# A transformer tower: q and k of a head in one strip of 32 partitions, with k permuted to the front on VectorE

## What was changed

The weights are laid out so that a strip of 32 partitions holds q of a head in rows 0 to 15 and k of the same head in rows 16 to 31. Three chunks are projected instead of six. ScalarE takes each chunk out of PSUM twice: once with a scale that is 1 on the first 16 rows of a strip and 0 on the others (q), once with the reverse (k at the back, with -1 put into row 0). VectorE then rotates every strip by 16 partitions with `stream_shuffle`, which brings k to rows 0 to 15 and the -1 to row 16; it no longer evicts q and k itself. The v projection uses banks 1 and 2 instead of 0 and 1, the waits follow, and the merged order is another one.

```diff
-ORDER = "AAFFFFAFFFFAFFFAFAAFAAFAFFFFAFFFAFFAFFAAFAFAAFAAFAFAFAFAFFAAAFFFAFAFFAFFAAAAAFAFAFAFAFAAFAAAFAAFAFAFAFAFAAFAF"
+ORDER = "AAFFFFFFAAFAAAAAFAFAFFAFAFAAFFAFFFAAFAFFAFAFAFAFAFFAFAAFFFFAAFFFAFFAAAAAFFAFAFFAFAFAAAFFFAFAAFAAFAFAFAFAFAAFAF"
...
+K_ROWS = list(range(D, SR)) + list(range(D))
-        QK = 2 * C
+QK = C
...
# ScalarE
                 elif step == "qk":
-                    dst, c, bk, n = ((q, 0, 2, 0), (q, 2, 0, 2), (k, 1, 2, 4))[i]
-                    act.wait_ge(qk_done, count(qk_done, g, QK * L + n + 1))
-                    act.activation(dst[:, c, :], A[:, bk, :], ACT.Identity,
-                                   bias=qkb[L][:, n:n + 1]).then_inc(qk_act, 1)
+                    src = A[:, (2, 3, 0)[i], :]
+                    act.wait_ge(qk_done, count(qk_done, g, C * L + i + 1))
+                    if i == 0 and any_yet(st_done, g, T * L):
+                        act.wait_ge(st_done, count(st_done, g, T * L))
+                    act.activation(q[:, i, :], src, ACT.Identity, bias=qb[L][:, i:i + 1],
+                                   scale=front[:, 0:1]).then_inc(q_out, 1)
+                    if any_yet(k_out, g, C * (L - 1) + i + 1):
+                        act.wait_ge(k_out, count(k_out, g, C * (L - 1) + i + 1))
+                    act.activation(kback[:, i, :], src, ACT.Identity, bias=kb[L][:, i:i + 1],
+                                   scale=back[:, 0:1]).then_inc(kback_out, 1)
...
# VectorE
                 elif step == "qk":
-                    dst, c, bk, n = ((q, 1, 3, 1), (k, 0, 1, 3), (k, 2, 3, 5))[i]
-                    dve.wait_ge(qk_done, count(qk_done, g, QK * L + n + 1))
-                    dve.tensor_scalar(dst[:, c, :], A[:, bk, :], qkb[L][:, n:n + 1], None, ALU.add).then_inc(qk_dve, 1)
+                    if i == 0 and any_yet(st_done, g, T * L):
+                        dve.wait_ge(st_done, count(st_done, g, T * L))
+                    dve.wait_ge(kback_out, count(kback_out, g, C * L + i + 1))
+                    apart(dve, g)
+                    dve.stream_shuffle(k[:, i, :], kback[:, i, :], K_ROWS).then_inc(k_out, 1)
...
# TensorE
-                    elif i == 2:
-                        pe.wait_ge(qk_act, count(qk_act, g, C * L + 1))
-                    weights_first(A[:, (2, 0, 2)[i], :], wqk[L], 2 * i * P, P, xa).then_inc(qk_done, 1)
-                    if i == 2:
-                        pe.wait_ge(qk_dve, count(qk_dve, g, C * L + 1))
-                    weights_first(A[:, (3, 1, 3)[i], :], wqk[L], (2 * i + 1) * P, P, xa).then_inc(qk_done, 1)
+                    weights_first(A[:, (2, 3, 0)[i], :], wqk[L], i * P, P, xa).then_inc(qk_done, 1)
                 elif step == "v":
-                    if i == 0:
-                        pe.wait_ge(qk_act, count(qk_act, g, C * L + 2))
-                    else:
-                        pe.wait_ge(qk_dve, count(qk_dve, g, C * L + 2))
-                    tokens_first(A[:, i, 0:E], xa, 2 * i, wv[L], 0, E)
-                    tokens_first(A[:, i, E:2 * E], xa, 2 * i + 1, wv[L], 0, E).then_inc(v_done, 1)
+                    if i == 1:
+                        pe.wait_ge(kback_out, count(kback_out, g, C * L + 1))
+                    tokens_first(A[:, 1 + i, 0:E], xa, 2 * i, wv[L], 0, E)
+                    tokens_first(A[:, 1 + i, E:2 * E], xa, 2 * i + 1, wv[L], 0, E).then_inc(v_done, 1)
                 elif step == "peak":
...
-                            pe.wait_ge(qk_act, count(qk_act, g, C * L + 3))
-                            pe.wait_ge(qk_dve, count(qk_dve, g, C * L + 3))
+                            pe.wait_ge(k_out, count(k_out, g, C * (L + 1)))
                             pe.wait_ge(v_out, count(v_out, g, 2 * L + 2))
```

More of the change, by code:

```diff
@@ L67, in merged_order @@
     return order
-ORDER = "AAFFFFAFFFFAFFFAFAAFAAFAFFFFAFFFAFFAFFAAFAFAAFAAFAFAFAFAFFAAAFFFAFAFFAFFAAAAAFAFAFAFAFAAFAAAFAAFAFAFAFAFAAFAF"
+ORDER = "AAFFFFFFAAFAAAAAFAFAFFAFAFAAFFAFFFAAFAFFAFAFAFAFAFFAFAAFFFFAAFFFAFFAAAAAFFAFAFFAFAFAAFFFAFAAFAAFAFAFAFAFAAFAF"
 def tower(nc, x_ids, W, qk_w, v_w, qk_b, v_b, out_w, out_b, ln1_g, ln1_b, mlp_w1, mlp_b1, mlp_w2, mlp_b2,
@@ L126, in tower @@
         qkb = [sb(f"qkb{L}", [P, QK]) for L in range(2)]
+        qb = [sb(f"qb{L}", [P, C]) for L in range(2)]
+        kb = [sb(f"kb{L}", [P, C]) for L in range(2)]
         b1 = sb("b1", [P, NB, MH])
@@ L138, in tower @@
         ident = sb("ident", [P, P])
-        minus = sb("minus", [P, J])
+        first = sb("first", [P, J])
+        front = sb("front", [P, J])
+        back = sb("back", [P, 1])
         before = sb("before", [P, NEXP, NEXP])
@@ L152, in tower @@
         k = sb("k", [P, C, N])
+        kback = sb("kback", [P, C, N])
         val = sb("val", [P, T, H, SR])
@@ L212, in tower @@
         att_lo = sem("att_lo", 8)
-        qk_done = sem("qk_done", 2 * QK)
-        qk_act = sem("qk_act", QK)
-        qk_dve = sem("qk_dve", QK)
+        qk_done = sem("qk_done", 2 * C)
+        q_out = sem("q_out", 2 * C)
+        kback_out = sem("kback_out", 2 * C)
+        k_out = sem("k_out", 2 * C)
         v_done = sem("v_done", 4)
@@ L388, in _ @@
             const(pool.memset(ident[:, :], 0.0), False)
-            const(pool.memset(minus[:, :], 0.0), False)
+            const(pool.memset(first[:, :], 0.0), False)
+            const(pool.memset(front[:, :], 1.0), False)
             const(pool.memset(before[:, :, :], 1.0), False)
@@ L401, in _ @@
                                      base=-1, pattern=[[1, NEXP], [-1, NEXP]], channel_multiplier=0))
-            const(pool.affine_select(out=minus[:, :], in_=minus[:, :], compare_op=ALU.not_equal, fill=-1.0,
-                                     base=-D, pattern=[[-SR, J]], channel_multiplier=1))
+            const(pool.affine_select(out=first[:, :], in_=first[:, :], compare_op=ALU.not_equal, fill=-1.0,
+                                     base=0, pattern=[[-SR, J]], channel_multiplier=1))
+            const(pool.affine_select(out=front[:, :], in_=front[:, :], compare_op=ALU.is_ge, fill=0.0,
+                                     base=0, pattern=[[-SR, J]], channel_multiplier=1))
+            const(pool.affine_select(out=front[:, :], in_=front[:, :], compare_op=ALU.is_ge, fill=0.0,
+                                     base=D - 1, pattern=[[SR, J]], channel_multiplier=-1))
             pool.memset(a_ve[:, :], 0.0).then_inc(const_ready, 1)
@@ L567, in _ @@
                 link(dve.tensor_tensor(out=gb[:, :], in0=src[:, 32:32 + NEXP], in1=gb[:, :], op=ALU.add))
-            link(dve.tensor_reduce(minus[:, 0:1], minus[:, :], AX.X, ALU.add))
+            link(dve.tensor_reduce(first[:, 0:1], first[:, :], AX.X, ALU.add))
+            link(dve.tensor_reduce(front[:, 0:1], front[:, :], AX.X, ALU.add))
+            link(dve.tensor_scalar(back[:, :], front[:, 0:1], -1.0, 1.0, ALU.mult, ALU.add))
             for L in range(2):
-                link(dve.tensor_scalar(qkb[L][:, C:QK], qkb[L][:, C:QK], minus[:, 0:1], None, ALU.add))
+                link(dve.tensor_scalar(qb[L][:, :], qkb[L][:, :], front[:, 0:1], None, ALU.mult))
+                link(dve.tensor_scalar(kb[L][:, :], qkb[L][:, :], back[:, 0:1], first[:, 0:1], ALU.mult, ALU.add))
             e2 = r1[:, :, :].rearrange("p t n -> p (t n)")
@@ L646, in attention @@
                     dve.tensor_tensor(out=val[:, 2 * i:2 * i + 2, :, 0:D],
-                                      in0=A[:, i, 0:2 * E].rearrange("p (t h d) -> p t h d", t=2, h=H),
+                                      in0=A[:, 1 + i, 0:2 * E].rearrange("p (t h d) -> p t h d", t=2, h=H),
                                       in1=heads(vb[L][:, :]).unsqueeze(1).to_broadcast([P, 2, H, D]),
@@ L998, in strips @@
     def strips(a):
-        out = np.zeros(a.shape[:-1] + (2 * H, SR), a.dtype)
-        out[..., 0:D] = a[..., 0:2 * E].reshape(a.shape[:-1] + (2 * H, D))
-        return out.reshape(a.shape[:-1] + (2 * H * SR,))
+        both = a[..., 0:2 * E].reshape(a.shape[:-1] + (2, H, D))
+        return np.moveaxis(both, -3, -2).reshape(a.shape[:-1] + (2 * E,))
     w = [i["L0_attn_w_qkv"], i["L0_ffn_in_w"].T]
```

## The program it belongs to

```python
h = tok(x, W)                                   # table lookup, id 0 gives zeros
h = h + attn(_layernorm(h), w_qkv, b_qkv, w_out, b_out)
h = h + ffn(_layernorm(h), ...)

# both attentions, per sequence and head:
qkv = x @ w_qkv + b_qkv                         # q, k, v: 12 heads of 16 each
attn = softmax(q @ k.T / sqrt(16))
out = (attn @ v).reshape(...) @ w_out + b_out

# ffn: ln1, the second attention, then
x = x + gelu(x @ mlp_w1 + mlp_b1) @ mlp_w2 + mlp_b2
xm = ln2(x);  comb = top-2 softmax gates of xm @ gate_w.T + gate_b
x = x + sum_e comb[..., e] * (gelu(xm @ exp_w1[e] + exp_b1[e]) @ exp_w2[e] + exp_b2[e])
```

## Baseline

| | |
|---|---|
| time, median of 3 runs | 4779.26 us (4778.47 to 4786.93) |
| time of the profiled execution | 4785.65 us |
| its span | 4783.9 us, granted TensorE clock 0.976 |
| TensorE matmul busy | 4503.7 us (94%) |
| TensorE weight load busy | 3841.2 us (80%) |
| VectorE busy | 2182.4 us (46%) |
| ScalarE busy | 1903.2 us (40%) |
| GpSimd busy | 529.0 us (11%) |

### Its profile

The page is one execution under the profiler, slowest core; times in us unless marked ns, Lnnn a source line. Parts: engine busy times, 40 slices in busy tenths (PEclk is TensorE's granted clock), DMA queues, the critical chain, the costliest instruction groups (busy, mean ns, idle before and its releaser), DMA issues.

```text
span 4783.9 us, 100196 instructions
## 1 busy us (share of the span) xinstructions
PE 4503.7 (94%) x39744; PEld 3841.2 (80%) x39744; DVE 2182.4 (46%) x4908; ACT 1903.2 (40%) x2330; POOL 529.0 (11%) x536
## 2 busy tenths in 40 slices
PE   5799999999999999999999999999999999999998
PEld 4588888888888888888888888888888888878887
DVE  4444444444444444444444444444444444444441
ACT  0244343444443444443443443443443443433442
POOL 1101101101101011101011101011101011011000
PEclk8799999999999999999999999999999999999999
DMA  3000000000000000000000000000000000000000
GB/s 86 4 8 5 8 5 8 8 8 4 8 5 8 8 6 6 7 6 8 8 5 7 5 8 8 8 5 7 5 8 8 8 5 7 5 8 8 8 1 7
DMA packets 41083, 41.33 MB, mean 9 GB/s; under 512 B 12914, under 2 KB 36850, under 8 KB 40692
## 3 DMA queue, kind: packets, MB, share of 16 engines
q1 hardware_dynamic: 34548, 22.43, 1.7%
q0 software_dynamic: 6144, 12.59, 1.0%
HBM read 22.42 MB, written 12.58 MB: 7 GB/s over the span
## 4 chain that ended last, share of the span: by engine, by line
PE 77%; DVE 9%; issue 7%; ACT 3%; POOL 2%; DVEq 0%; SPq 0%; ACTq 0%; DMA 0%; POOLq 0%
PE db L969 18%; PE u L815 5%; PE att L880 5%; PE att L905 5%; PE ob L917 4%; PE u L818 4%; PE u L819 4%; PE u L817 4%; PE u L816 4%; DVE top L656 2%; PE att L815 2%; PE ob L923 2%; PE att L817 2%; PE att L818 2%; PE att L816 2%
## 5 line engine op out<-in xcount | busy, mean ns | idle before, releaser
L969 PE MATMUL db<-w,hid 128*128 128x192 f32 x7680 | 1370.7, 328 | 35.6 <-DVE xf L715 35.6
L512 ACT ACTIVATE hid<-u,b 128x512 f32<-128x512 f32 x960 | 657.6, 688 | 1607.7 <-PE u L819 1605.9
L969 PEld LDWEIGHTS db<-w,hid 128*128 128x128 f32 x7680 | 1235.1, 190 | 62.2 <-DVE xf L715 54.8
L656 DVE TENSOR_REDUCE top<-att 128x12 f32<-128x1536 f32 x256 | 450.3, 1759 | 306.9 <-PE att L880 306.9
L815 PE MATMUL u<-fa,w_hi 128*128 128x512 f32 x960 | 453.3, 472 | 60.0 <-issue 40.6
L484 ACT ACTIVATE prob<-att 128x1536 f32<-128x1536 f32 x256 | 371.7, 1452 | 236.7 <-PE att L905 235.7
L722 DVE SCALAR_TENSOR_TENSOR xf<-db,comb,xf 128x192 f32<-128x192 f32 x512 | 212.8, 416 | 546.8 <-PE db L969 546.8
L412 POOL TENSOR_SCALAR a_ve<-a_mv 128x4 f32<-128x4 f32 x96 | 22.0, 229 | 3413.7 <-DVE a_mv L589 3413.7
L819 PE MATMUL u<-fa,w_tail 128*128 128x512 f32 x960 | 391.4, 408 | 0.0
L818 PE MATMUL u<-fa,w_tail 128*128 128x512 f32 x960 | 391.3, 408 | 0.0
L817 PE MATMUL u<-fa,w_lo 128*128 128x512 f32 x960 | 391.1, 407 | 0.0
(11 more groups left out here) (181 smaller groups left out, 6983.9 us busy)
## 6 DMA issues: line engine op xcount, KB each, us to landing
out<-xf SPq DMA_DIRECT2D x128, 96.0 KB, 1.6
w<-in_exp_w SPq DMA_DIRECT2D x4, 576.0 KB, 10.2
emb<-in_table,idx POOLq DMA_INDIRECT x128, 2.6
hid<-in_exp_w SPq DMA_DIRECT2D x4, 384.0 KB, 4.7
hid<-in_exp_w SPq DMA_DIRECT2D x8, 192.0 KB, 4.2
hid<-in_qk_w SPq DMA_DIRECT2D x2, 384.0 KB, 4.6
hid<-in_qk_w SPq DMA_DIRECT2D x4, 192.0 KB, 5.0
w<-in_mlp_w SPq DMA_DIRECT2D x1, 576.0 KB, 7.6
```

What stands on the lines that cost most here:

```text
L512: act.activation(hid[:, b % 2, i, :], U[u % 2][:, :], ACT.Gelu, bias=b1[:, b, i:i + 1]).then_inc(gelu_done, 1)
L656: dve.tensor_reduce(top[:, i % 2, :, :].rearrange("p c (j r) -> p j c r", j=J)[:, :, :, D], A[:, :, 0:CW].rearrange("p j (c n) -> p j c n" ...
L969: mm = pe.matmul(dst, hid[:, b % 2, m, tok], w2[b][:, m, :], start=(b == 0 and m == 0), stop=(m == MH - 1))
```

## Measured

The edit saved 3.6% of the run time.

| | before | after |
|---|---|---|
| time, median | 4782.30 us (4 runs, 4778.47 to 4786.93) | 4612.32 us (4 runs, 4602.71 to 4615.58) |
| ratio | | 0.9641 (95% interval 0.9623 to 0.9659) |
| span of the profiled execution | 4783.9 us | 4613.8 us |
| TensorE matmul busy, instructions | 4503.7 us, 39744 | 4309.9 us, 38772 |
| TensorE without a matmul (span less busy) | 280.2 us | 303.9 us |

The account below looks back on a forecast made before the run. TensorE was taken to bound the kernel in the steady state. From 4779 us, 227 saved by removed chunks, 35 returned by waits and 8 off the start-up gave 4579 us, range 4540 to 4640 (faster 0.93, same 0.02, slower 0.05).

Parts of the forecast that it names:

- The price of the removed work: q and k projection on TensorE: three chunks fewer save 3.54 us a layer by matmul starts, 227 us in all.
- The tail: Evictions and permutation after the q, k, v projection: nearly covered by TensorE's work, 0 to 0.5 us wait a layer.
- The permutation: VectorE's rotation of k after ScalarE's evictions: three a layer, estimated at 0.75 us each like its present 128x512 evictions.
- One term: ScalarE's evictions of q and k from PSUM: 6 a layer instead of 3, at 0.69 us each.
- The step that failed: Waits at the projection: tail and new order together give some 30 to 40 us back, 35 in the sum.
- a wait of 1 us a group at the first layer's projection: Between turn and first layer's projection: one feed-forward step left instead of three, so 1 us a group allowed.
- the start-up: Start of the kernel, 207 us: loses a few microseconds, 8 us in the sum.
- an allowance of 35 us: Tail waits and the first layer's projection wait together: some 30 to 40 us come back, entered as 35.

## Looking back

### Why the prediction was right, and where it was off

**Main cause.** TensorE bounds the kernel (it is busy 94% of the time before the change), and the change takes 3 of 6 projection chunks of q and k from it in each of 64 layer passes. With every chunk projected twice, and all else as in the changed kernel, the time was 4838.3 us instead of 4612.3: the removed matmuls are worth 226 us. Of these, 56 us came back, so that 170 us remain (4782.3 to 4612.3 us).

**The price of the removed work was right.** The prediction took it from matmul starts, 7.08 us for six chunks, which gives 227 us for all groups; 226 were measured, in the new order. Matmul durations would have misled: 15 matmuls of about 0.40 us in 64 passes sum to 384 us, as each overlaps the next one.

**The tail was hidden in the new order, as forecast.** ScalarE now takes each chunk out of PSUM twice, and VectorE permutes k behind it. The prediction allowed 0 to 0.5 us a layer for q, k and v to leave PSUM in this way, that is up to 32 us. TensorE waits for k only 1.2 us and for v 2.4 us in the whole execution. With the permutation left out, and the scores reading k from where ScalarE puts it, the time was 4619.2 us, no different. The permutation was taken at 0.75 us and took 0.74. The Trainium skill (VectorE: DVE Perf Modes, "The perf-mode tier table (the rule you actually need)") gives it about 2400 ns for 2048 elements, at one rate for bf16 and float32; scaled to the 512 elements here that is an estimate of 0.6 us, and the trace's 0.74 decides.

**One term was a little small, with no effect that the waits show.** ScalarE's evictions were priced at 0.69 us and took 0.78, now that they have a scale from a [128,1] tile beside the bias. The Trainium skill (ScalarE: Activation LUTs, "What ACT_TABLE_LOAD costs") states that each such pointer operand adds about 93 ns; the trace agrees with 94 ns (0.690 to 0.784 us).

**The step that failed is where the gain comes back.** The prediction put 30 to 40 us on the evictions and on a wait of 1 us a group at the first layer's projection, and took 8 us off for the start-up; it had no term for a fall of the clock. At the projection TensorE waited 20.9 us, 4.9 before the change. The start-up gave 2.4 us, by the first transposes (72.4 us after the start instead of 74.8); the rest of the 8 had been counted with the 227 already, in the first group's own chunks. What the prediction did not see is the layer norm of the feed-forward steps. In the kernel before, the norm's statistics and normalisation run on VectorE while TensorE works through the six chunks, and TensorE waits for them 4.8 us in all. Three chunks no longer cover it, and each order pays in its own way:

- In the old order TensorE waits for the norm beside the projection, 57.1 us in place of 4.8, and for v 12.6 us in place of 1.5. With the shorter projection and the old order the kernel took 4623.9 us, about 160 us less than before.
- The new order moves the norm among the first scores. There its statistics stand ahead of a row maximum on VectorE, TensorE has no other matmuls at that place, and it waits 2.44 us in a group; its waits for row maxima sum to 90.9 us in place of 15.5. The kernel before, given the new order, took 4844.8 us, about 60 us more, and has the same 90.9 us. With that order on both sides the change is worth all of its price, 232 us.

So the new order did not make the gain: on the changed kernel the two orders give 4612.3 and 4623.9 us. If it saves anything there, it is some 12 us, and the intervals of the two ratios overlap.

**A part of the new order's cost is the clock.** The kernel before and its variant in the new order issue the same matmuls. Of the 61 us between their spans, 27 are idle time and 34 are more busy time of TensorE, at a mean clock of 0.964 instead of 0.976. The trace of the changed kernel shows the granted clock at 0.50, the 1.2 GHz level, behind the 2.44 us wait. In the old order, with its waits of some 1.7 us, the mean clock stays at 0.977. Ten matmuls a group whose result nobody reads, put into that wait, made the changed kernel faster: 4583.7 us, with the mean clock at 0.979 instead of 0.962. This is shown for the wait among the first scores; which part of the 56 us each smaller wait holds was not tried, nor was an order that gives the norm other matmuls to run under.

**The range.** 4579 us was forecast, with 4540 to 4640. Of the miss of 33 us, 29 are the return, 56 us measured against 27 in the sum (35 less the 8 of the start-up); 3 are the median of the kernel before, 4779 in the sum and 4782.3 over four runs. The price of the removed matmuls was sound, but that the time stayed within the range is partly luck: an allowance of 35 us, of which the waits at the projection and for k and v used some 18 (16 and 2 more than before the change), stood in for a wait and a fall of the clock that the prediction did not have.

### What to carry to other kernels

Price removed matmuls by the distance of their starts, then ask what else ran on the other engines under them: matmuls that were long enough to cover another stage's latency may no longer cover it once they are halved. Test an issue order tuned to the new lengths on the old kernel as well, since only the four combinations tell what the order costs and what the change is worth. Where TensorE waits, look at the granted clock behind the wait, not only at the idle time: of the 61 us that the new order cost the kernel before, 27 were idle time and 34 busy time, at a lower mean clock.

### What the hardware showed that was not expected

Adding work made the kernel faster: 320 matmuls of about 74 us in all, put into idle stretches of 2.44 us behind which the granted clock fell from full to 0.50, shortened it by 23 to 29 us and raised the mean clock from 0.962 to 0.979. A scale read per partition beside the bias costs an activation of 128x512 elements 94 ns (690 to 784), 14% of it.
